# Layer 0's convolution with its products written slot by slot, and ScalarE in place of GpSimd for the wrapped ones

## The chip, the cores and the metric

The kernel runs on one core of one Trainium2 chip. The metric is device time in microseconds from start to end of one execution; the median of the runs before is 3508.59 us.

## The reference, cut to what matters

The program is a two-layer network over 16 sequences of 256 channels and 512 positions. Only the attention of layer 0 is touched: 32 heads of 8 channels, in which the key and the value are both the context, and the query is the normalised input.

```
kv = jnp.einsum('bhil,bhjl->bijhl', k_, v_)
kv_f = jnp.fft.rfft(kv, n=fft_size)
kernel_f = jnp.fft.rfft(ssm_kernel, n=fft_size)
y = jnp.fft.irfft(kv_f * kernel_f, n=fft_size)[..., :L]
out = y + kv * D[None, None, None, :, None]
out = jnp.einsum('bijhl,bhil->bjhl', out, q_)
```

So for each head every product of two of its eight channels is convolved along the positions with that head's kernel, and the results are weighted with the query and summed over i. Since k and v are the same, the product (i, j) is the product (j, i).

## The kernel before

`ssm_attention` holds the positions on the 128 partitions, in `LT` = 4 tiles. The products of a head are kept as diagonals: for a shift d of 0 to 4 (`ND` = 5) the product of channel i with channel i + d, wrapped round at 8. These are 5 x 8 = 40 columns for each of the `B` = 16 sequences, 640 in all. The convolution is a matmul with a Toeplitz strip of the head's kernel; it is done in fp32, and a matmul stands in the trace as two records.

A *round* is one tile `lt` of one head `h`; there are 128. The engines work like this:

- SyncE loads the strip of a head, two buffers.
- ScalarE copies a head's context and query columns to `kw` and `qw`, 12 wide (8, and the first 4 again), so that a shift is an offset (lines 283 to 285). Two buffers each, released by `kw_free` and `qw_free`.
- GpSimd multiplies `kw` with itself shifted and writes `kv` (line 300), four instructions a head. `kv` has two buffers, released by TensorE (`kv_free`).
- TensorE does, for tile `lt`, 2 (lt + 1) matmuls of 320 columns, one half of the sequences after the other, each half into its own PSUM bank of `py` (line 339). There are banks for four rounds; VectorE releases them with `y_free`.
- VectorE multiplies y with the query (lines 365 and 366, each once per half): the *straight* products y(d, i) q(i + d), five slots of eight results, and the *wrapped* ones, y(d, i) q(i) for d of 1 to 3, which belong to the result i + d. These are written into slots of 16 with an offset of d, so that they can run past 8. `terms` has 14 slots of 8 floats for a sequence, two buffers. What the shift leaves free stays zero from a clear at the start (line 391).
- GpSimd folds each 16-wide slot to 8 by adding its halves (line 310).
- VectorE sums the 8 slots of each result (line 372) and writes them into the query's place in `qT`.

The order on each engine is written out by hand. On VectorE it is: the four multiplies of a round, the sum of the round before, release of the bank. The sum waits for the fold (`folded`), and the next multiplies wait for that sum (`out_done`). On GpSimd the products of the next head and the folds of this head alternate. The sum reads a result's eight slots with a step of 8 floats:

```
terms[:, lt % 2, :, 0:SUMMED * HD0].rearrange("p b (k j) -> p b j k", j=HD0), AX.X, ALU.add).then_inc(out_done, 1)
```

Of the kernel before, what the change touches and what calls it, by code (L numbers as in the profile page):

```python
# [19 lines left out]
ALU = mybir.AluOpType  # L20
ACT = mybir.ActivationFunctionType
AX = mybir.AxisListType

P = 128
B, C, L = 16, 256, 512
CT, LT = C // P, L // P
# [84 lines left out]
H0, HD0 = 32, 8  # L111
ND = HD0 // 2 + 1
WRAP = HD0 + ND - 1
NBH = B // 2
COLS = NBH * ND * HD0
WRAPPED = ND - 2
SUMMED = ND + WRAPPED
SLOTS = SUMMED + 2 * WRAPPED
# [127 lines left out]
def ssm_attention(nc, kpad, qT, cT):  # L246


    NB4 = LT * B
    with Stage(nc, "ssm") as st:  # L250
        strip = st.sb("strip", [P, 2, L])
        kw, qw = st.sb("kw", [P, 2, NB4, WRAP]), st.sb("qw", [P, 2, NB4, WRAP])
        kv = st.sb("kv", [P, 2, LT, B * ND * HD0])
        terms = st.sb("terms", [P, 2, B, SLOTS * HD0])
        py = [st.ps(f"y{i}", [P, 512]) for i in range(8)]
        sl, strip_free = st.sems("strip_loaded", 2), st.sem("strip_free")
        kw_done, kw_free, qw_done, qw_free = st.sem("kw_done"), st.sem("kw_free"), st.sem("qw_done"), st.sem("qw_free")
        kv_done, kv_free = st.sem("kv_done"), st.sem("kv_free")
        y_done, y_free, terms_done, folded, out_done, cleared = (
            st.sem(n) for n in ("y_done", "y_free", "terms_done", "folded", "out_done", "cleared"))  # L260
        block = st.block()

        def head(t, h):

            return t[:, :, :, bass.ds(HD0 * h, HD0)].rearrange("p t b c -> p (t b) c")

        @block.sync
        def _(sp):
# [7 lines left out]

        @block.scalar
        def _(act):
            with act.Fori(0, H0 // 2) as g:
                for s in range(2):  # L280
                    h = 2 * g + s
                    for src, dst, free, done in ((cT, kw, kw_free, kw_done), (qT, qw, qw_free, qw_done)):
                        act.wait_ge(free, h + 1)
                        nc.scalar.copy(dst[:, s, :, 0:HD0], head(src, h)).then_inc(done, 1)
                        nc.scalar.copy(dst[:, s, :, HD0:WRAP], head(src, h)[:, :, 0:WRAP - HD0]).then_inc(done, 1)  # L285

        @block.gpsimd
        def _(pool):
            pool.sem_inc(kw_free, 2)

            def products(h, s, t):

                if t == 0:
                    pool.wait_ge(kw_done, 2 * (h + 1))
                    pool.wait_ge(kv_free, h + 1)
                k = kw[:, s, t * B:(t + 1) * B, :]
                a = bass.AP(tensor=k.tensor, offset=k.offset, ap=[list(k.ap[0]), [WRAP, B], [0, ND], [1, HD0]])
                b = bass.AP(tensor=k.tensor, offset=k.offset, ap=[list(k.ap[0]), [WRAP, B], [1, ND], [1, HD0]])
                o = kv[:, s, t, :].rearrange("p (b d i) -> p b d i", d=ND, i=HD0)
                nc.gpsimd.tensor_tensor(o, a, b, ALU.mult).then_inc(kv_done, 1)  # L300
                if t == LT - 1:
                    pool.wait_ge(kv_done, LT * (h + 1))
                    pool.sem_inc(kw_free, 1)

            def fold(h, t):

                pool.wait_ge(terms_done, LT * h + t + 1)
                wide = terms[:, t % 2, :, SUMMED * HD0:].rearrange("p b (k w j) -> p b k w j", w=2, j=HD0)
                out = terms[:, t % 2, :, ND * HD0:SUMMED * HD0].rearrange("p b (k j) -> p b k j", j=HD0)
                nc.gpsimd.tensor_tensor(out, wide[:, :, :, 0, :], wide[:, :, :, 1, :], ALU.add).then_inc(folded, 1)  # L310

            def body(h, s):
                for t in range(LT):
                    products(h + 1, 1 - s, t)
                    fold(h, t)

            for t in range(LT):
                products(0, 0, t)
            body(0, 0)
            with pool.Fori(0, H0 // 2 - 1) as g:  # L320
                body(2 * g + 1, 1)
                body(2 * g + 2, 0)
            for t in range(LT):
                fold(H0 - 1, t)

        @block.tensor
        def _(pe):
            pe.sem_inc(strip_free, 2)
            pe.sem_inc(kv_free, 2)
            with pe.Fori(0, H0 // 2) as g:  # L330
                for s in range(2):
                    h = 2 * g + s
                    pe.wait_ge(sl[s], 16 * (g + 1))
                    for lt in range(LT):
                        pe.wait_ge(kv_done, LT * h + lt + 1)
                        pe.wait_ge(y_free, LT * h + lt + 1)
                        for half in range(2):
                            for mt in range(lt + 1):
                                i = nc.tensor.matmul(py[2 * lt + half][:, 0:COLS],  # L339
                                                     strip[:, s, (lt - mt) * P:(lt - mt + 1) * P],  # L340
                                                     kv[:, s, mt, half * COLS:(half + 1) * COLS],
                                                     start=(mt == 0), stop=(mt == lt))
                        i.then_inc(y_done, 1)
                    pe.wait_ge(y_done, LT * (h + 1))
                    pe.sem_inc(strip_free, 1)
                    pe.sem_inc(kv_free, 1)

        @block.vector
        def _(dve):
            def multiply(h, s, lt):  # L350

                dve.wait_ge(y_done, LT * h + lt + 1)
                if type(h) is not int or LT * h + lt >= 2:
                    dve.wait_ge(out_done, LT * h + lt - 1)
                for half in range(2):
                    y = py[2 * lt + half][:, 0:COLS].rearrange("p (b d i) -> p b d i", d=ND, i=HD0)
                    q = qw[:, s, lt * B + half * NBH:lt * B + (half + 1) * NBH, :]
                    tm = terms[:, lt % 2, half * NBH:(half + 1) * NBH, :]
                    part, width = list(q.ap[0]), SLOTS * HD0
                    shifted = bass.AP(tensor=q.tensor, offset=q.offset, ap=[part, [WRAP, NBH], [1, ND], [1, HD0]])  # L360
                    same = bass.AP(tensor=q.tensor, offset=q.offset, ap=[part, [WRAP, NBH], [0, WRAPPED], [1, HD0]])
                    straight = bass.AP(tensor=tm.tensor, offset=tm.offset, ap=[list(tm.ap[0]), [width, NBH], [HD0, ND], [1, HD0]])
                    wrapped = bass.AP(tensor=tm.tensor, offset=tm.offset + SUMMED * HD0 + 1,
                                      ap=[list(tm.ap[0]), [width, NBH], [2 * HD0 + 1, WRAPPED], [1, HD0]])
                    nc.vector.tensor_tensor(straight, y, shifted, ALU.mult)
                    i = nc.vector.tensor_tensor(wrapped, y[:, :, 1:ND - 1, :], same, ALU.mult)  # L366
                i.then_inc(terms_done, 1)

            def add(h, lt):

                dve.wait_ge(folded, LT * h + lt + 1)
                nc.vector.tensor_reduce(  # L372
                    qT[:, lt, :, bass.ds(HD0 * h, HD0)],
                    terms[:, lt % 2, :, 0:SUMMED * HD0].rearrange("p b (k j) -> p b j k", j=HD0), AX.X, ALU.add).then_inc(out_done, 1)

            def body(h, s, first=False):
                dve.wait_ge(qw_done, 2 * (h + 1))
                for lt in range(LT):
                    multiply(h, s, lt)

                    if lt > 0:
                        add(h, lt - 1)
                    elif not first:
                        add(h - 1, LT - 1)
                    dve.wait_ge(terms_done, LT * h + lt + 1)
                    dve.sem_inc(y_free, 1)  # L386
                dve.sem_inc(qw_free, 1)

            dve.sem_inc(qw_free, 2)
            dve.sem_inc(y_free, LT)  # L390
            nc.vector.memset(terms[:, :, :, :], 0.0).then_inc(cleared, 1)
            dve.wait_ge(cleared, 1)
            body(0, 0, first=True)
            body(1, 1)
            with dve.Fori(1, H0 // 2) as g:
                body(2 * g, 0)
                body(2 * g + 1, 1)
            add(H0 - 1, LT - 1)


# [1555 lines left out]
```

## Time and profile before

| what | value |
|---|---|
| median of three runs | 3508.59 us (3506.92 to 3515.72) |
| span of the profiled execution | 3555.5 us |
| VectorE busy | 2208.1 us, 62% |
| TensorE busy | 2753.8 us, 77% |
| GpSimd busy | 1258.6 us, 35% |
| ScalarE busy | 1178.6 us, 33% |
| sums of the convolution (line 372) | 128 of 2007 ns, 256.8 us |
| multiplies of the convolution (lines 365, 366) | 256 of 486 ns and 256 of 347 ns, 213.1 us |
| matmuls of the convolution (line 339) | 1280 records, 373.0 us busy |

The profile is of one execution. In it an engine is busy while it runs an instruction; the idle time ahead of a group of instructions is given with what ended it (`<-`). Matmuls are pipelined: their starts are measured and their ends modelled, so a row of matmuls is best read from start to start. The profiled execution is 47 us longer than the median of the runs. The convolution takes 102 to 551 us of its span, about an eighth; the layers after it fill the rest.

### The profile page before, as it was taken

Reading aid. Unit: us, or ns where it says so; the run is one execution under the profiler, and the core shown is the slowest. Engines: PE = TensorE matmul, PEld = TensorE weight load, DVE = VectorE, ACT = ScalarE, POOL = GpSimd, SP = SyncE. Lnnn points to the kernel's source line nnn. Section 1 sums busy time; section 2 is a strip of 40 time slices with the busy share of each in tenths; the row PEclk is TensorE's granted clock in tenths of the full one; section 3 lists DMA queues with packets and bytes.
Section 4 is the critical chain, followed back from the end, with each engine's and each line's share of the span. In section 5 each row is a group of like instructions: output and inputs, shape, how many; then the busy total and the mean of one; then the engine's idle time right before and its main releaser. Section 6 shows DMA issues by size and latency. Waiting matters only on the chain. (4 is left out here: it accounts for less than half of the span.)

```text
span 3555.5 us, 49525 instructions
## 1 busy us (share of the span) xinstructions
PE 2753.8 (77%) x13814; PEld 1425.9 (40%) x13814; DVE 2208.1 (62%) x5103; ACT 1178.6 (33%) x1589; POOL 1258.6 (35%) x1338
## 2 busy tenths in 40 slices
PE   5888883378888459999999999999866765777773
PEld 4555552233333213433333333344335553444441
DVE  7899996588888656666656665566426663232331
ACT  5211113533433114444545454444431111111210
POOL 0566660033344131111211111111016664666663
PEclk7999996599999769999999999999987676777876
DMA  4100005100000045433334433443011114888887
GB/s 178 34 21 18 21 15 189 51 1 0 0 0 0 18 92 87 69 60 61 70 62 73 71 63 62 74 67 59 1 39 54 60 54 102 173 171 175 177 176 170
DMA packets 200118, 254.60 MB, mean 72 GB/s; under 512 B 28080, under 2 KB 136880, under 8 KB 199216
## 3 DMA queue, kind: packets, MB, share of 16 engines
q1 hardware_dynamic: 165168, 185.54, 22.9%
q0 software_dynamic: 34816, 67.30, 10.4%
q8 instruction: 81, 1.33, 0.2%
q14 instruction: 53, 0.43, 0.1%
HBM read 174.79 MB, written 85.61 MB: 73 GB/s over the span
## 5 line engine op out<-in xcount | busy, mean ns | idle before, releaser
L1181 DVE TENSOR_REDUCE att_mx<-att_pm 128x1 f32<-128x512 f32 x1024 | 640.2, 683 | 228.6 <-PE att_pm L1351 224.4
L1249 ACT ACTIVATE att_pT<-att_pex 128x1024 f32<-128x1024 f32 x512 | 519.9, 1024 | 496.7 <-PE att_pex L1377 494.9
L1351 PE MATMUL att_pm<-att_ks,att_qs 96*128 96x512 bf16 x1024 | 369.8, 402 | 81.5 <-DVE att_mx L1181 52.9
L1214 POOL TENSOR_TENSOR att_prt<-att_qf,att_prt 128x512 bf16<-128x512 f32 x64 | 74.0, 1156 | 1000.6 <-ACT att_prt L1242 1000.6
L339 PE MATMUL ssm_y<-ssm_kv,ssm_strip 128*128 128x320 f32 x1280 | 373.0, 441 | 64.5 <-DVEq L386 36.8
L1377 PE MATMUL att_pex<-att_qs,att_ks 99*128 99x512 bf16 x1024 | 313.2, 388 | 10.1 <-ACT att_pT L1249 7.4
L339 PEld LDWEIGHTS ssm_y<-ssm_kv,ssm_strip 128*128 128x128 f32 x1280 | 235.3, 191 | 202.0 <-issue 98.7
L1364 PE MATMUL att_pav<-att_pT,att_va 128*32 128x512 f32 x2048 | 251.5, 610 | 18.4 <-issue 18.4
L372 DVE TENSOR_REDUCE qT<-ssm_terms 128x1024 f32 (+1 forms) x128 | 256.8, 2007 | 0.0
L1351 PEld LDWEIGHTS att_pm<-att_ks,att_qs 96*128 96x128 bf16 x1024 | 91.7, 99 | 397.4 <-DVE att_mx L1181 256.0
L1743 POOL DMA_INDIRECT acc<-moe_y,moe_iy x128 | 204.4, 1597 | 52.6 <-issue 51.4
L1505 POOL DMA_INDIRECT slot_table<-route_entry,route_target x192 | 188.0, 979 | 64.5 <-issue 64.5
L300 POOL TENSOR_TENSOR ssm_kv<-ssm_kw 128x640 f32<-128x640 f32 x128 | 160.5, 1255 | 101.1 <-ACT ssm_kw L285 100.9
L310 POOL TENSOR_TENSOR ssm_terms<-ssm_terms 128x384 f32<-128x384 f32 x128 | 127.6, 997 | 161.6 <-DVE ssm_terms L366 161.6
L790 ACT ACTIVATE ffn_th<-ffn_pg,ffn_chalf 128x512 f32<-128x512 f32 x128 | 88.0, 688 | 283.0 <-PE ffn_pv L842 204.7
L842 PE MATMUL ffn_pg<-w1T,ffn_xqT 128*128 128x512 bf16 x512 | 134.2, 385 | 58.1 <-DVE ffn_hm L689 39.0
L1855 PE MATMUL moe_pt<-ident,moe_xg 128*128 128x128 f32 x512 | 90.6, 335 | 110.5 <-DMA moe_xg<-xrows,moe_ix 110.5
L1872 PE MATMUL moe_pd<-moe_wd,moe_h 64*128 64x512 f32 x256 | 162.9, 766 | 13.0 <-DVE moe_h L1819 9.3
L1864 PE MATMUL moe_pu<-moe_xT,moe_wu 128*128 128x256 f32 x512 | 164.2, 476 | 2.7 <-DMA moe_wd<-in_L_ffn_w_down 1.8
L1864 PEld LDWEIGHTS moe_pu<-moe_xT,moe_wu 128*128 128x128 f32 x512 | 115.2, 237 | 84.8 <-issue 61.4
L1377 PEld LDWEIGHTS att_pex<-att_qs,att_ks 99*128 99x128 bf16 x1024 | 99.7, 100 | 104.6 <-ACT att_pT L1249 17.1
L746 POOL TENSOR_TENSOR ffn_pad<-ffn_zero 128x1 f32<-128x1 f32 x128 | 33.5, 262 | 302.2 <-DVE ffn_sc L706 288.1
(269 smaller groups left out, 4598.5 us busy)
## 6 DMA issues: line engine op xcount, KB each, us to landing
qk_parts<-att_prt SPq DMA_DIRECT2D x64, 384.0 KB, 2.5
att_qs<-qk_parts SPq DMA_DIRECT2D x192, 128.0 KB, 4.4
att_ks<-qk_parts SPq DMA_DIRECT2D x192, 128.0 KB, 7.5
moe_wu<-in_L_ffn_w_up SPq DMA_DIRECT2D x64, 256.0 KB
tin_xin<-in_x SPq DMA_DIRECT2D x16, 512.0 KB, 3.3
tin_cin<-in_ctx SPq DMA_DIRECT2D x16, 512.0 KB, 4.1
ssm_strip<-kpad SPq DMA_DIRECT2D x32, 256.0 KB, 3.0
tout_xin<-in_x SPq DMA_DIRECT2D x16, 512.0 KB, 3.4
```

The source lines that it names most:

```text
L300: nc.gpsimd.tensor_tensor(o, a, b, ALU.mult).then_inc(kv_done, 1)
L339: i = nc.tensor.matmul(py[2 * lt + half][:, 0:COLS], strip[:, s, (lt - mt) * P:(lt - mt + 1) * P], kv[:, s, mt, half * COLS:(half + 1) * C ...
L372: nc.vector.tensor_reduce(qT[:, lt, :, bass.ds(HD0 * h, HD0)], terms[:, lt % 2, :, 0:SUMMED * HD0].rearrange("p b (k j) -> p b j k", j=HD0 ...
L1181: nc.vector.tensor_reduce(mx[:, c:c + 1], pm[c % 2][:, :], AX.X, ALU.max).then_inc(S["mx_out"], 1)
L1249: nc.scalar.activation(pT[:, u % 2, h, :, :], pex[h % 2][:, :, :], ACT.Exp, scale=SCALE).then_inc(S["ex_out"], 1)
L1351: nc.tensor.matmul(pm[c % 2][:, :], qs[0:KS, s, j, q * P:(q + 1) * P], ks[0:KS, s, j, :], start=True, stop=True).then_inc(S["mx_mm"], 1)
L1364: mm = nc.tensor.matmul(pav[32 * i:32 * i + 32, :], va[:, s, 2 * half + k, (GH * g + i) * VW:(GH * g + i) * VW + 32], pT[:, half, i, k, :] ...
L1377: mm = nc.tensor.matmul(pex[h % 2][:, k, :], ks[0:KS + PARTS, s, GH * (u // 2) + h, key * P:(key + 1) * P], qs[0:KS + PARTS, s, GH * (u // ...
L1505: nc.gpsimd.indirect_dma_start(out=table[:, :], out_offset=bass.IndirectOffsetOnAxis(ap=target[:, slot, k:k + 1], axis=0), in_=entry[:, sl ...
L1743: nc.gpsimd.indirect_dma_start(out=acc[:, :], out_offset=bass.IndirectOffsetOnAxis(ap=iy[:, s, j:j + 1], axis=0), in_=y[:, s, j, :], in_of ...
L1864: mm = nc.tensor.matmul(pu[s][:, :], wu[:, s, k, :], xT[:, s, k, :], start=(k == 0), stop=(k == LT - 1))
L1872: mm = nc.tensor.matmul(pd[2 * s + j][:, :], h[:, s, j * P:(j + 1) * P], wd[:, s, :], start=True, stop=True)
```

## The change

All of it is in `ssm_attention`.

- The diagonals are stored with the slot innermost: `kv` and y are ordered sequence, i, d in place of sequence, d, i.
- y of a round lies in one PSUM tile of two banks in which each sequence has 64 floats, 40 of them used, so that one instruction can read all 16 sequences. The matmuls are the same in number and size; their output is now eight runs of 40.
- `terms` has, for a sequence, 11 rows (8 results and 3 beyond) of 8 slots. VectorE does two multiplies a round: the straight ones write rows of five neighbouring floats; the wrapped ones write slot 4 + d of row i + d, each nine floats behind the last.
- Rows 8 to 10 hold what runs past the end. ScalarE copies them to the rows 0 to 2, three small copies a round (`place`). Nothing is added, the target slots were free. GpSimd's fold and the clear at the start go.
- The sum reads eight neighbouring floats.
- The semaphore `terms_done` also releases y to TensorE, and `y_free` goes.

```diff
-        terms = st.sb("terms", [P, 2, B, SLOTS * HD0])
-        py = [st.ps(f"y{i}", [P, 512]) for i in range(8)]
+        terms = st.sb("terms", [P, 2, B, TB])
+        py = [st.ps(f"y{i}", [P, B, PAD]) for i in range(LT)]
...
+            def place(h, t):
+
+                act.wait_ge(terms_done, LT + LT * h + t + 1)
+                tm = terms[:, t % 2, :, :]
+                for d in range(1, WRAPPED + 1):
+                    at_d = ND - 1 + d
+                    i = nc.scalar.copy(view(tm, at_d, (TB, B), (SL, d)), view(tm, HD0 * SL + at_d, (TB, B), (SL, d)))
+                i.then_inc(placed, 1)
+
+            def body(h, s, last=False):
+                place(h, 0)
+                if not last:
+                    extend(cT, kw, kw_free, kw_done, h + 2, s)
+                for t in range(1, LT):
+                    place(h, t)
+                if not last:
+                    extend(qT, qw, qw_free, qw_done, h + 2, s)
...
-                pool.wait_ge(terms_done, LT * h + t + 1)
-                wide = terms[:, t % 2, :, SUMMED * HD0:].rearrange("p b (k w j) -> p b k w j", w=2, j=HD0)
-                out = terms[:, t % 2, :, ND * HD0:SUMMED * HD0].rearrange("p b (k j) -> p b k j", j=HD0)
-                nc.gpsimd.tensor_tensor(out, wide[:, :, :, 0, :], wide[:, :, :, 1, :], ALU.add).then_inc(folded, 1)
...
+            with pool.Fori(0, H0 // 2) as g:
+                for s in range(2):
+                    for t in range(LT):
+                        products(2 * g + s, s, t)
...
-                        pe.wait_ge(y_free, LT * h + lt + 1)
+                        pe.wait_ge(terms_done, LT * h + lt + 1)
                         for half in range(2):
                             for mt in range(lt + 1):
-                                i = nc.tensor.matmul(py[2 * lt + half][:, 0:COLS],
+                                i = nc.tensor.matmul(py[lt][:, half * NBH:(half + 1) * NBH, 0:ND * HD0],
...
-                    nc.vector.tensor_tensor(straight, y, shifted, ALU.mult)
-                    i = nc.vector.tensor_tensor(wrapped, y[:, :, 1:ND - 1, :], same, ALU.mult)
-                i.then_inc(terms_done, 1)
+                y, q, tm = py[lt][:, :, :], qw[:, s, lt * B:(lt + 1) * B, :], terms[:, lt % 2, :, :]
+                nc.vector.tensor_tensor(view(tm, 0, (TB, B), (SL, HD0), (1, ND)),
+                                        view(y, 0, (PAD, B), (ND, HD0), (1, ND)),
+                                        view(q, 0, (WRAP, B), (1, HD0), (1, ND)), ALU.mult)
+                nc.vector.tensor_tensor(view(tm, SL + ND, (TB, B), (SL, HD0), (SL + 1, WRAPPED)),
+                                        view(y, 1, (PAD, B), (ND, HD0), (1, WRAPPED)),
+                                        view(q, 0, (WRAP, B), (1, HD0), (0, WRAPPED)), ALU.mult).then_inc(terms_done, 1)
...
-                dve.wait_ge(folded, LT * h + lt + 1)
+                dve.wait_ge(placed, LT * h + lt + 1)
                 nc.vector.tensor_reduce(
                     qT[:, lt, :, bass.ds(HD0 * h, HD0)],
-                    terms[:, lt % 2, :, 0:SUMMED * HD0].rearrange("p b (k j) -> p b j k", j=HD0), AX.X, ALU.add).then_inc(out_done, 1)
+                    view(terms[:, lt % 2, :, :], 0, (TB, B), (SL, HD0), (1, SL)), AX.X, ALU.add).then_inc(out_done, 1)
...
-            nc.vector.memset(terms[:, :, :, :], 0.0).then_inc(cleared, 1)
```

VectorE, one round inside the loop over heads, before (a row is a line, an operation, what it writes and reads, and its shape; ISA and REGISTER_ALU rows set registers for the waits and addresses):

```order
L365 TENSOR_TENSOR ssm_terms<-ssm_y,ssm_qw 128x8x40
L366 TENSOR_TENSOR ssm_terms<-ssm_y,ssm_qw 128x8x3x8
L365 TENSOR_TENSOR ssm_terms<-ssm_y,ssm_qw 128x8x40
L366 TENSOR_TENSOR ssm_terms<-ssm_y,ssm_qw 128x8x3x8
L371 ISA
L372 ISA
L372 TENSOR_REDUCE qT<-ssm_terms 128x16x8
L352 REGISTER_ALU
```

The same round of the same engine now:

```order
L372 TENSOR_TENSOR ssm_terms<-ssm_y,ssm_qw 128x16x8x5
L375 TENSOR_TENSOR ssm_terms<-ssm_y,ssm_qw 128x16x8x3
L381 ISA
L382 ISA
L382 TENSOR_REDUCE qT<-ssm_terms 128x16x8
L368 REGISTER_ALU
```

Four multiplies for half the sequences each have become two for all of them; the sum stands where it stood.

ScalarE, one head inside its loop, before:

```order
L284 COPY ssm_kw<-X 128x64x8
L285 COPY ssm_kw<-X 128x64x4
L284 REGISTER_ALU
L284 COPY ssm_qw<-qT 128x64x8
L285 COPY ssm_qw<-qT 128x64x4
```

ScalarE, the first half of one head inside its loop, now:

```order
L298 COPY ssm_terms<-ssm_terms 128x16
L298 COPY ssm_terms<-ssm_terms 128x16x2
L298 COPY ssm_terms<-ssm_terms 128x16x3
L288 REGISTER_ALU
L289 ISA
L289 COPY ssm_kw<-X 128x64x8
L290 COPY ssm_kw<-X 128x64x4
L294 REGISTER_ALU
L298 COPY ssm_terms<-ssm_terms 128x16
L298 COPY ssm_terms<-ssm_terms 128x16x2
L298 COPY ssm_terms<-ssm_terms 128x16x3
```

The placing of the first tile stands ahead of the context's extension, that of the other three behind it; after the last of them comes the query's extension. Both are now those of two heads ahead. The first two heads are extended before the loop.

## Rows read from the trace of the kernel before

**Rows 1.** Busy time by stretches of the stage; PEclk is the granted clock.

```profile
core 0: us, PE busy (x) PEld busy (x) DVE busy (x) ACT busy (x) POOL busy (x), PEclk, DMA share, GB/s
...
300.00:400.00 100.00, 85.57 (x296) 53.56 (x294) 97.41 (x146) 13.76 (x32) 64.53 (x59) 1.00 0.06 18
400.00:500.00 100.00, 84.52 (x291) 52.47 (x290) 97.33 (x146) 12.27 (x28) 64.42 (x60) 1.00 0.07 21
```

**Rows 2.** Groups of instructions, 96 to 552 us, costliest first.

```profile
line engine op names shapes xcount | busy us, mean ns | idle before us <-releasers
L339 PE MATMUL ssm_y<-ssm_kv,ssm_strip 128*128 128x320 f32 x1280 | 373.0, 441 | 64.5 <-DVEq L386 36.8 <-POOL ssm_kv L300 19.0 <-PE ssm_y L339 8.7
L372 DVE TENSOR_REDUCE qT<-ssm_terms 128x1024 f32 (+1 forms) x128 | 256.8, 2007 | 0.0
L300 POOL TENSOR_TENSOR ssm_kv<-ssm_kw 128x640 f32<-128x640 f32 x128 | 160.5, 1255 | 101.1 <-ACT ssm_kw L285 100.9 <-POOL ssm_kv L300 0.2
L310 POOL TENSOR_TENSOR ssm_terms<-ssm_terms 128x384 f32<-128x384 f32 x128 | 127.6, 997 | 161.6 <-DVE ssm_terms L366 161.6
L365 DVE TENSOR_TENSOR ssm_terms<-ssm_y,ssm_qw 128x320 f32<-128x320 f32 x256 | 124.3, 486 | 16.7 <-PE ssm_y L339 5.1
L366 DVE TENSOR_TENSOR ssm_terms<-ssm_y,ssm_qw 128x192 f32<-128x192 f32 x256 | 88.8, 347 | 0.0
...
L284 ACT COPY ssm_qw<-qT 128x512 f32 x32 | 19.8, 619 | 359.6 <-DVEq L387 359.6
L285 ACT COPY ssm_qw<-qT 128x256 f32 x32 | 12.8, 400 | 0.0
L391 DVE MEMSET ssm_terms<- 128x3584 f32 x1 | 3.0, 3045 | 1.8 <-issue 1.8
```

**Rows 3.** Order of time on VectorE, one round and its neighbours.

```profile
start us, us, engine line op out<-in xcount [idle before <-releaser]
...
302.78 1.99 DVE L372 TENSOR_REDUCE qT<-ssm_terms 128x1024 f32 x1
304.88 0.49 DVE L365 TENSOR_TENSOR ssm_terms<-ssm_y,ssm_qw 128x320 f32<-128x320 f32 x1
305.29 0.35 DVE L366 TENSOR_TENSOR ssm_terms<-ssm_y,ssm_qw 128x192 f32<-128x192 f32 x1
305.55 0.48 DVE L365 TENSOR_TENSOR ssm_terms<-ssm_y,ssm_qw 128x320 f32<-128x320 f32 x1
305.95 0.35 DVE L366 TENSOR_TENSOR ssm_terms<-ssm_y,ssm_qw 128x192 f32<-128x192 f32 x1
306.22 2.00 DVE L372 TENSOR_REDUCE qT<-ssm_terms 128x1024 f32 x1
```

**Rows 4.** Order of time on TensorE, 300 to 333 us.

```profile
304.77 1.32 PE L339 MATMUL ssm_y<-ssm_kv,ssm_strip 128*128 128x320 f32 x4 [0.54 <-PE ssm_y L339]
...
318.97 3.66 PE L339 MATMUL ssm_y<-ssm_kv,ssm_strip 128*128 128x320 f32 x12 [1.02 <-POOL ssm_kv L300]
323.68 8.00 PE L339 MATMUL ssm_y<-ssm_kv,ssm_strip 128*128 128x320 f32 x28 [1.05 <-DVEq L386]
332.22 1.04 PE L339 MATMUL ssm_y<-ssm_kv,ssm_strip 128*128 128x320 f32 x3 [0.54 <-PE ssm_y L339]
```

**Rows 5.** Nearest rows: a sum over neighbours, and a small ScalarE instruction.

```profile
L694 DVE TENSOR_REDUCE ffn_amj<-ffn_hm 128x1 f32<-128x512 f32 x128 | 87.1, 681 | 1.1
...
95.86 0.20 ACT L216 ACTIVATE tin_rs<-tin_ve 128x2 f32<-128x2 f32 x1 [1.87 <-DVE tin_ve L180]
```

**Rows 6.** Order of time at the two ends of the stage.

```profile
105.62 13.65 PE L339 MATMUL ssm_y<-ssm_kv,ssm_strip 128*128 128x320 f32 x40 [5.40 <-POOL ssm_kv L300]
...
119.82 2.39 PE L339 MATMUL ssm_y<-ssm_kv,ssm_strip 128*128 128x320 f32 x8 [0.54 <-PE ssm_y L339]
...
546.57 3.88 DVE L372 TENSOR_REDUCE qT<-ssm_terms 128x1024 f32 x2
551.49 1.99 ACT L424 COPY tout_qs<-qT 128x1024 f32 x2 [31.04 <-PEq L428]
```

More of the change, by code:

```diff
@@ L249, in ssm_attention @@
     NB4 = LT * B
+    PAD = 64
+    JW = HD0 + WRAPPED
+    SL = ND + WRAPPED
+    TB = JW * SL
     with Stage(nc, "ssm") as st:
@@ L258, in ssm_attention @@
         kv_done, kv_free = st.sem("kv_done"), st.sem("kv_free")
-        y_done, y_free, terms_done, folded, out_done, cleared = (
-            st.sem(n) for n in ("y_done", "y_free", "terms_done", "folded", "out_done", "cleared"))
+        y_done, terms_done, placed, out_done = (st.sem(n) for n in ("y_done", "terms_done", "placed", "out_done"))
         block = st.block()
@@ L265, in head, with view @@
             return t[:, :, :, bass.ds(HD0 * h, HD0)].rearrange("p t b c -> p (t b) c")
+        def view(t, offset, *dims):
+            return bass.AP(tensor=t.tensor, offset=t.offset + offset, ap=[list(t.ap[0]), *[list(d) for d in dims]])
         @block.sync
@@ L278, in _, with extend @@
         def _(act):
[L279 to L285, printed above, removed]
+            def extend(src, dst, free, done, h, s):
+                act.wait_ge(free, h + 1)
+                nc.scalar.copy(dst[:, s, :, 0:HD0], head(src, h)).then_inc(done, 1)
+                nc.scalar.copy(dst[:, s, :, HD0:WRAP], head(src, h)[:, :, 0:WRAP - HD0]).then_inc(done, 1)
+            def place(h, t):
[13 more added lines that the diff above has]
+                    extend(qT, qw, qw_free, qw_done, h + 2, s)
+            for h in range(2):
+                extend(cT, kw, kw_free, kw_done, h, h)
+                extend(qT, qw, qw_free, qw_done, h, h)
+            with act.Fori(0, H0 // 2 - 1) as g:
+                body(2 * g, 0)
+                body(2 * g + 1, 1)
+            body(H0 - 2, 0, last=True)
+            body(H0 - 1, 1, last=True)
         @block.gpsimd
@@ L296, in products @@
                 k = kw[:, s, t * B:(t + 1) * B, :]
-                a = bass.AP(tensor=k.tensor, offset=k.offset, ap=[list(k.ap[0]), [WRAP, B], [0, ND], [1, HD0]])
-                b = bass.AP(tensor=k.tensor, offset=k.offset, ap=[list(k.ap[0]), [WRAP, B], [1, ND], [1, HD0]])
-                o = kv[:, s, t, :].rearrange("p (b d i) -> p b d i", d=ND, i=HD0)
+                a = view(k, 0, (WRAP, B), (1, HD0), (0, ND))
+                b = view(k, 0, (WRAP, B), (1, HD0), (1, ND))
+                o = kv[:, s, t, :].rearrange("p (b i d) -> p b i d", d=ND, i=HD0)
                 nc.gpsimd.tensor_tensor(o, a, b, ALU.mult).then_inc(kv_done, 1)
@@ L303, in products @@
                     pool.sem_inc(kw_free, 1)
-            def fold(h, t):
-                pool.wait_ge(terms_done, LT * h + t + 1)
-                wide = terms[:, t % 2, :, SUMMED * HD0:].rearrange("p b (k w j) -> p b k w j", w=2, j=HD0)
-                out = terms[:, t % 2, :, ND * HD0:SUMMED * HD0].rearrange("p b (k j) -> p b k j", j=HD0)
-                nc.gpsimd.tensor_tensor(out, wide[:, :, :, 0, :], wide[:, :, :, 1, :], ALU.add).then_inc(folded, 1)
[L312 to L324, printed above, removed]
+            with pool.Fori(0, H0 // 2) as g:
+                for s in range(2):
+                    for t in range(LT):
+                        products(2 * g + s, s, t)
         @block.tensor
@@ L354, in multiply @@
                     dve.wait_ge(out_done, LT * h + lt - 1)
[L355 to L364, printed above, removed]
-                    nc.vector.tensor_tensor(straight, y, shifted, ALU.mult)
-                    i = nc.vector.tensor_tensor(wrapped, y[:, :, 1:ND - 1, :], same, ALU.mult)
@@ L384, in body @@
                         add(h - 1, LT - 1)
-                    dve.wait_ge(terms_done, LT * h + lt + 1)
-                    dve.sem_inc(y_free, 1)
+                dve.wait_ge(terms_done, LT + LT * (h + 1))
                 dve.sem_inc(qw_free, 1)
             dve.sem_inc(qw_free, 2)
-            dve.sem_inc(y_free, LT)
-            nc.vector.memset(terms[:, :, :, :], 0.0).then_inc(cleared, 1)
-            dve.wait_ge(cleared, 1)
+            dve.sem_inc(terms_done, LT)
             body(0, 0, first=True)
```

## The prediction

> **What bounds the kernel now.** I read the convolution stage of layer 0 alone, since the change touches nothing else; the next stage begins at 551.49 us of the span [rows 6]. First the busy time by stretches [rows 1]: in each 100 us between 300 and 500 us VectorE is busy 97 us, TensorE about 85 us at a granted clock of 1.00, GpSimd 64 us, ScalarE 12 to 14 us. VectorE is the bound. The groups of the stage [rows 2] say the same from the other side: the three VectorE groups wait for nearly nothing (idle 0.0, 16.7 and 0.0 us in 450 us), while TensorE's matmuls wait 36.8 us for VectorE and GpSimd's fold 161.6 us for it.
>
> One round (one tile of 128 positions of one head) is read from the order of time on VectorE [rows 3]: the four multiplies start 0.41, 0.26, 0.40 and 0.27 us apart, each a little before the one ahead has ended, and the sum is followed by the next multiply 2.10 us after its own start. That is 3.44 us, and four rounds are 13.7 us a head. The last matmuls of a head and the first of the next stand just as far apart in TensorE's rows: 332.22 less 318.97 us is 13.25, and 318.97 less 304.77 is 14.20, so 13.73 on average [rows 4].
>
> What TensorE could do if nobody held it is in the same rows: the rounds of a head have 4, 8, 12 and 16 matmul records. Where the first two run on, they take 3.66 us; the last two take 8.00 us; between heads it waits 0.54 us for its own last matmul [rows 4]. That is **12.2 us a head**, 1.53 us below VectorE's 13.73. So the most that a lighter VectorE can give is 31 heads times 1.53, some 47 us (the first head is already TensorE's, see below).
>
> **What each part costs.** The two multiply rows give a line: 486 ns for 320 elements and 347 ns for 192 [rows 2], so 1.086 ns for an element and 139 ns fixed. The sum takes 2007 ns for 1024 elements [rows 2], which on the same fixed part is 1.82 ns for an element. A sum over 512 neighbouring floats takes 681 ns [rows 5], so it lies on the multiplies' line (139 + 512 x 1.086 = 695). The old sum reads its eight addends 32 bytes apart, and I take the difference, 0.74 ns an element, as the price of hopping.
>
> *The sum* now reads eight neighbouring floats: 681 + 512 x 1.086 = 1237 ns. If the price was not that of hopping, it stays at 2007; these are the two ends, and I take 1237, since the 512-float row is the only other sum of any length and lies on the line.
>
> *The first multiply* handles 640 elements in one instruction: 139 + 640 x 1.086 = 834 ns, with all operands in runs of five. If runs of five were as dear as hops, 139 + 640 x 1.82 = 1304 ns. The old multiplies ran at the full rate in runs of eight, and five is nearer to eight than to one, so I take 834, up to 900.
>
> *The second multiply* has 384 elements and writes each of them nine floats from the last: between 139 + 384 x 1.086 = 556 ns and 139 + 384 x 1.82 = 838 ns. The write pattern is that of the old sum's read, so I take 838.
>
> The Trainium skill, "Vector Engine (DVE) Microarchitecture Reference", section "Measured stream behaviour on trn2", speaks against this change here: a destination alone that steps by 24 words at every element cost 2.50 ns a column there, more than a source that hops (1.73). By that figure the second multiply would be an estimated 139 + 384 x 2.50 = 1099 ns, a head on VectorE 12.4 us instead of the 11.4 below, and the time some 3469 instead of 3460. No row here shows a stepping destination; for a source the trace has 1.82.
>
> *Overlap.* Multiplies start 0.08 to 0.09 us before the one ahead ends, and the sum costs 0.11 us beyond its duration [rows 3], because the next multiply waits for it. That wait stays.
>
> *The round*: (0.834 - 0.09) + (0.838 - 0.08) + (1.237 + 0.11) = 2.85 us, or **11.4 us a head** on VectorE; 10.3 with a second multiply at the full rate, 11.7 with the first at 900 ns. All three are under 12.2, so TensorE becomes the bound.
>
> *The fold on GpSimd* goes (128 instructions of 997 ns, [rows 2]). It ran beside VectorE's next multiplies, nobody waited for it (the sum's idle time is 0.0), so the time gained is nothing; but GpSimd now runs the products of a head without waiting for a round. Before, TensorE waited 19.0 us in all for products (5.4 us of it at the very start) [rows 2, 6], since the products stood behind a fold. Four products of 1255 ns are 5.0 us a head against 12.2, started as soon as TensorE has released the slot, a whole head ahead. The products' own new order (rows of five with one operand held) may cost more: even at twice 1255 ns they would be 10 us, still hidden.
>
> *The placing on ScalarE* is new: three copies a round of 16, 32 and 48 elements, in place of the fold, between a multiply and its sum. A ScalarE instruction of two elements takes 0.20 us, and one of 512 takes 0.62, so one of 48 lies near 0.24 [rows 2, 5]: 0.7 us a round, and 2.7 us a head. The head extensions take 2 x (0.62 + 0.40) = 2.0 us a head there already [rows 2]. They now stand in ScalarE's queue behind the placing of a tile. At worst a placing starts behind an extension of 1.0 us and ends 1.7 us after its multiplies. The sum that needs it is issued only after the sum before it and the next pair of multiplies, 1.35 + 1.50 = 2.85 us later, so it is hidden. Nothing else waits behind ScalarE: the extensions are for two heads ahead.
>
> *The clear of the terms* (3.0 us, once, [rows 2]) stood before the first multiply, which waits for TensorE anyway: nothing. The buffer release for TensorE comes from the multiply itself and not from a step behind the sum's issue: at most 0.1 us a round, off the path now. No DMA is added or moved, SP's queue stays.
>
> *The sum of it.* TensorE starts the second head at 119.82 us, and the first is one unbroken row of 40 matmuls, which stays [rows 6]. 31 heads x 12.2 - 0.54 ends its last matmul at 497.5 us. Behind it stand two multiplies (1.5), the sum of the round before (1.35), and the last sum (1.24): some 4.2 us, so VectorE ends at 501.7. Before it ended at 546.57 + 3.88 = 550.45 us [rows 6]. That is 48.7 us less, and what follows begins on a barrier and is unchanged. The profiled execution has a span of 3555.5 us, 47 us above the median 3508.59 of the runs; the stage's gain is a difference at clock 1.00 throughout [rows 1], so I carry it over as it is: 3508.6 - 48.7 = **3460 us**.
>
> **Rivals.**
> *The multiplies cost more, and VectorE stays the bound.* Break-even is 12.2 / 4 = 3.05 us a round, only 0.20 us above my 2.85. With the first multiply halfway between its ends (1.07 us) the round is 3.08, a head 12.3, and the time 3508.6 - 31 x 1.4 = 3465; with both multiplies at the hopping price it is 3.32, a head 13.3, and the time 3495. For it: no row shows runs of five or a stepping destination. Against: the runs of eight cost nothing visible. The stretch is 3465 to 3495, its middle about 3478.
> *The sum gets no cheaper.* Its price may lie in the 128 separate results (5.9 ns for each more than the line) rather than in the hops; the trace has no other sum with many results. Then a round with full-rate multiplies is 0.744 + 0.476 + 2.12 = 3.34 us, a head 13.36, and the time 3497. With the second multiply at its hopping price it is 3.62, a head 14.5, and the time 3508.6 + 31 x 0.76 = 3532, **slower than before**: this is the side where the change spends more on writing scattered than it saves. It decides from a sum above about 1.82 us.
> *TensorE's output now has gaps*: eight runs of 40 floats, 64 apart, where it was one run of 320. At the price of a hop (0.74 ns) for eight hops a matmul it is 6 ns of 286 (8.00 us / 28) and nothing. The gain is gone when each of the 40 records takes 38 ns more (1.53 / 40).
> The Trainium skill, "PSUM — Partial Sum Buffer", section "Specifications", says that any pattern that is not contiguous slows matmuls significantly. No row here has such an output. Were each column to pay the ratio 1.82 / 1.086 seen on VectorE, 40 x 286 ns would grow by 7.7 us a head to 19.9 us, and the time to 3700 us.
> *ScalarE's placing turns into the wait.* It would have to take above 2.85 us a round, four times the small copies' rows; then a head is near 13.7 and the time unchanged.
>
> **How the numbers follow.** Forecast (TensorE bound) 0.60; multiplies dearer 0.24; sum no cheaper 0.09 (0.04 without and 0.05 with the scattered write's price); gaps in the output 0.04; placing 0.03. The predicted time is the forecast's, 3460. The range goes from 3450 (the 12.2 us taken 0.3 us too high) to 3492, nearly the end of the second case: 0.60 and most of 0.24. A measurement here can tell about 0.3%, some 10 us: faster 0.60 + 0.24 + 0.02 = 0.86, within 0.3% 0.02 + 0.03 = 0.05, slower 0.05 + 0.04 = 0.09.
>
> **What would show it.** Right: sums near 1.24 us; second multiplies near 0.84; VectorE idle before the first multiply of some rounds until TensorE; TensorE's heads 12.2 us apart, the last 28 records of one in 8.0 us; small ScalarE copies near 0.2 us that no sum waits for; the stage's end near 502 us. Wrong: sums near 2.0 us, VectorE without idle time and heads above 12.4 us, longer rows of matmuls, or sums that wait for ScalarE.

## The result, and the profile after

The median goes from 3507.76 us (four runs) to 3449.61 us (four runs, 3447.52 to 3461.70): a ratio of 0.9841, with a 95% interval of 0.9821 to 0.9861. That is 58 us less, where the prediction had 48.7 us less and 3460 us. Its range, 3450 to 3492 us, was reckoned from a median of 3508.59 us before; on that base the measured ratio gives 3453 us, close to the lower end.

The profiled executions differ by more, 3555.5 against 3445.8 us. The convolution stage accounts for 62 us of that. The other 48 us lie in a stretch of the expert stage that the change does not touch: it took 400 us, from 2600 to 3000 us, in the profile of before, and 352 us in the profile of after. The two stretches (us, then busy us and counts of TensorE, its weight loads, VectorE, ScalarE and GpSimd, the granted clock, the share and rate of the DMAs), before and after:

```profile
2600.00:3000.00 400.00, 247.74 (x1300) 189.04 (x1300) 214.09 (x1264) 64.59 (x144) 211.65 (x257) 0.73 0.18 58
```

```profile
2538.00:2890.00 352.00, 228.79 (x1294) 167.82 (x1295) 215.93 (x1262) 65.45 (x144) 211.62 (x257) 0.80 0.21 65
```

The counts are the same within a few records, and the granted clock was 0.73 on average in the first and 0.80 in the second; what else made the first longer is not shown. So the medians and the stage are compared here, not the two spans.

The groups of the stage after the change (line, engine, operation, names, shapes, count, busy us, mean ns, idle time ahead and what ended it), which answer to [rows 2]:

```profile
L355 PE MATMUL ssm_y<-ssm_kv,ssm_strip 128*128 128x320 f32 x1280 | 355.0, 437 | 29.7 <-issue 15.7 <-PE ssm_y L355 8.7 <-DMA ssm_strip<-kpad 5.4
...
L332 POOL TENSOR_TENSOR ssm_kv<-ssm_kw 128x640 f32<-128x640 f32 x128 | 156.5, 1255 | 307.7 <-PEq L362 207.1 <-ACT ssm_kw L290 100.3 <-POOL ssm_kv L332 0.3
L382 DVE TENSOR_REDUCE qT<-ssm_terms 128x1024 f32 (+1 forms) x128 | 152.2, 1190 | 0.0
L375 DVE TENSOR_TENSOR ssm_terms<-ssm_y,ssm_qw 128x384 f32<-128x384 f32 x128 | 108.1, 845 | 0.0
L372 DVE TENSOR_TENSOR ssm_terms<-ssm_y,ssm_qw 128x640 f32<-128x640 f32 x128 | 107.5, 840 | 52.8 <-PE ssm_y L355 45.0
L298 ACT COPY ssm_terms<-ssm_terms 128x16 f32<-128x16 f32 (+2 forms) x384 | 71.4, 251 | 261.2 <-DVE ssm_terms L375 261.2
```

The sum takes 1190 ns where it took 2007, the two wide multiplies 840 and 845 ns. VectorE now waits 52.8 us, 45.0 of it for the matmuls; TensorE waits for no multiply at all. The scattered copies on ScalarE are there (251 ns each), and the sum's idle time is 0.0: no sum waits for them. GpSimd's fold is gone, and GpSimd waits 207.1 us for TensorE to release a slot.

The order of time on TensorE, which answers to [rows 4] (start us, duration us, instruction, and the idle time before it):

```profile
297.00 11.01 PE L355 MATMUL ssm_y<-ssm_kv,ssm_strip 128*128 128x320 f32 x40 [1.02 <-issue]
308.55 11.01 PE L355 MATMUL ssm_y<-ssm_kv,ssm_strip 128*128 128x320 f32 x40 [0.54 <-PE ssm_y L355]
320.62 11.01 PE L355 MATMUL ssm_y<-ssm_kv,ssm_strip 128*128 128x320 f32 x40 [1.07 <-issue]
```

A whole head is one unbroken row of 40 records in 11.01 us, and the pauses between heads are 0.54 and 1.02 to 1.07 us by turns. From 297.00 to 320.62 us stand two heads: 11.81 us each, against 13.73.

The order of time on VectorE over three rounds, which answers to [rows 3]:

```profile
301.40 0.84 DVE L372 TENSOR_TENSOR ssm_terms<-ssm_y,ssm_qw 128x640 f32<-128x640 f32 x1
302.14 0.84 DVE L375 TENSOR_TENSOR ssm_terms<-ssm_y,ssm_qw 128x384 f32<-128x384 f32 x1
302.82 1.19 DVE L382 TENSOR_REDUCE qT<-ssm_terms 128x1024 f32 x1
304.11 0.84 DVE L372 TENSOR_TENSOR ssm_terms<-ssm_y,ssm_qw 128x640 f32<-128x640 f32 x1
304.86 0.83 DVE L375 TENSOR_TENSOR ssm_terms<-ssm_y,ssm_qw 128x384 f32<-128x384 f32 x1
305.53 1.19 DVE L382 TENSOR_REDUCE qT<-ssm_terms 128x1024 f32 x1
308.05 0.84 DVE L372 TENSOR_TENSOR ssm_terms<-ssm_y,ssm_qw 128x640 f32<-128x640 f32 x1 [1.32 <-PE ssm_y L355]
```

Two rounds that wait for nobody are 2.71 us apart in their first multiplies (301.40 and 304.11): 0.74 + 0.68 + 1.29. The next round waits 1.32 us for TensorE. The end of the stage, which answers to [rows 6]:

```profile
473.75 11.01 PE L355 MATMUL ssm_y<-ssm_kv,ssm_strip 128*128 128x320 f32 x40 [0.54 <-PE ssm_y L355]
...
486.21 2.32 DVE L382 TENSOR_REDUCE qT<-ssm_terms 128x1024 f32 x2
...
489.54 1.99 ACT L431 COPY tout_qs<-qT 128x1024 f32 x2 [2.58 <-PEq L435]
```

The last matmul row ends at 473.75 + 11.01 = 484.76 us, the last sum at 488.53, and the next stage starts at 489.54, where it started at 551.49.

### The profile page after: what moved, and what is told of

It reads as the page before. It is cut to its first block and busy times, and to the rows that moved or that the text cites. A ratio compares the mean times of both kernels' runs of the same rounds, so it can differ in the third digit from the quotient of the medians.

```text
span 3445.8 us, 49439 instructions
## 1 busy us (share of the span) xinstructions
PE 2717.2 (79%) x13814; PEld 1410.0 (41%) x13814; DVE 2116.3 (61%) x4846; ACT 1246.7 (36%) x1973; POOL 1134.1 (33%) x1210
## 5 line engine op out<-in xcount | busy, mean ns | idle before, releaser
L355 PE MATMUL ssm_y<-ssm_kv,ssm_strip 128*128 128x320 f32 x1280 | 355.0, 437 | 29.7 <-issue 15.7
L355 PEld LDWEIGHTS ssm_y<-ssm_kv,ssm_strip 128*128 128x128 f32 x1280 | 242.2, 191 | 142.4 <-issue 41.2
L332 POOL TENSOR_TENSOR ssm_kv<-ssm_kw 128x640 f32<-128x640 f32 x128 | 156.5, 1255 | 307.7 <-PEq L362 207.1
L298 ACT COPY ssm_terms<-ssm_terms 128x16 f32<-128x16 f32 (+2 forms) x384 | 71.4, 251 | 261.2 <-DVE ssm_terms L375 261.2
L382 DVE TENSOR_REDUCE qT<-ssm_terms 128x1024 f32 (+1 forms) x128 | 152.2, 1190 | 0.0
L372 DVE TENSOR_TENSOR ssm_terms<-ssm_y,ssm_qw 128x640 f32<-128x640 f32 x128 | 107.5, 840 | 52.8 <-PE ssm_y L355 45.0
```

What stands on the lines that cost most here:

```text
L355: i = nc.tensor.matmul(py[lt][:, half * NBH:(half + 1) * NBH, 0:ND * HD0], strip[:, s, (lt - mt) * P:(lt - mt + 1) * P], kv[:, s, mt, half ...
L382: nc.vector.tensor_reduce(qT[:, lt, :, bass.ds(HD0 * h, HD0)], view(terms[:, lt % 2, :, :], 0, (TB, B), (SL, HD0), (1, SL)), AX.X, ALU.add ...
```

## The experiments

There were eight kernels. The theory was: the old sum was dear because it hopped; the change made it cheap, at the cost of a scattered write, and so VectorE handed the bound to TensorE, whose own pauses now set the time. The rivals: the price lies in the number of results; the gain comes from fewer instructions; something else than TensorE (ScalarE's copies, GpSimd's products, VectorE) is the bound now.

### e1: the sum hops again

```diff
-                    view(terms[:, lt % 2, :, :], 0, (TB, B), (SL, HD0), (1, SL)), AX.X, ALU.add)
+                    view(terms[:, lt % 2, :, :], 0, (TB, B), (1, SL), (SL, HD0)), AX.X, ALU.add)
```

> The changed kernel, with one edit: the sum still takes 8 x 128 elements into 128 results, but its innermost step is 8 floats instead of 1 (it adds rows instead of slots, so what it computes is changed). If the price of the old sum was that of hopping, the sum goes from 1.19 us back to about 2.0 us, a round on VectorE is 0.74 + 0.68 + 2.10 = 3.52 us, a head 14.1 us in place of 11.8, and the time 3449.6 + 31 x 2.3 = 3521 us, slower than the kernel before the change. If the price lay in the 128 separate results, or in another property of the old tile, the sum stays near 1.19 us and the time near 3450.

Measured: 3525.39 us; the ratio to the kernel before is 1.0056 (1.0039 to 1.0073). The groups:

```profile
L355 PE MATMUL ssm_y<-ssm_kv,ssm_strip 128*128 128x320 f32 x1280 | 374.9, 442 | 70.1 <-DVE ssm_terms L375 39.5 <-issue 14.6 <-PE ssm_y L355 8.6
L382 DVE TENSOR_REDUCE qT<-ssm_terms 128x1024 f32 (+1 forms) x128 | 253.4, 1980 | 0.0
...
L375 DVE TENSOR_TENSOR ssm_terms<-ssm_y,ssm_qw 128x384 f32<-128x384 f32 x128 | 107.1, 837 | 0.0
```

With the same 1024 elements and the same 128 results, the step alone takes the sum from 1190 to 1980 ns, and TensorE waits for the multiplies again (39.5 us). The price is that of the hops; the count of results is ruled out. This is also the prediction's slower rival made real: a kernel with the scattered write and the hopping sum is slower than before, by 0.6%.

### e2: the second multiply writes neighbours

```diff
-                nc.vector.tensor_tensor(view(tm, SL + ND, (TB, B), (SL, HD0), (SL + 1, WRAPPED)),
+                nc.vector.tensor_tensor(view(tm, SL + ND, (TB, B), (SL, HD0), (1, WRAPPED)),
...
+            nc.vector.memset(terms[:, :, :, :], 0.0).then_inc(cleared, 1)
+            dve.wait_ge(cleared, 1)
```

> The changed kernel, with the second multiply writing its 384 elements in runs of three neighbouring floats instead of nine floats apart (the wrapped products land in wrong slots; the terms are cleared once at the start so that nothing unset is read). If the scattered write is what makes it 845 ns, it falls to about 139 + 384 x 1.086 = 556 ns; if its operands (one repeated, one in runs of three) are to blame, it stays near 845. If TensorE is the bound, the time stays at 3450 us in either case; if VectorE still set the pace, 128 x 0.29 = 37 us would go, to 3413.

Measured: 3446.15 us; ratio to before 0.9835 (0.9815 to 0.9856), which lies within the interval of the change. Its multiplies:

```profile
L373 DVE TENSOR_TENSOR ssm_terms<-ssm_y,ssm_qw 128x640 f32<-128x640 f32 x128 | 107.4, 839 | 73.2 <-PE ssm_y L356 66.7
...
L376 DVE TENSOR_TENSOR ssm_terms<-ssm_y,ssm_qw 128x384 f32<-128x384 f32 x128 | 69.9, 546 | 0.0
```

It falls from 845 to 546 ns with the same operands, so the scattered write alone costs 0.78 ns an element, much as the hopping read does. The time hardly moves. The order of time shows how much a round really loses:

```profile
433.55 0.55 DVE L376 TENSOR_TENSOR ssm_terms<-ssm_y,ssm_qw 128x384 f32<-128x384 f32 x1
434.01 1.21 DVE L383 TENSOR_REDUCE qT<-ssm_terms 128x1024 f32 x1
```

The sum starts 0.46 us after the second multiply where it was 0.68, so 0.22 us a round and not 0.30: the shorter multiply overlaps less with the sum. Of these 128 x 0.22 = 28 us, some 20 turn up as idle time ahead of the first multiply (73.2 us where it was 52.8), and 2.4 go into sums of 1209 ns in place of 1190; why those are longer is open. VectorE is not the bound.

### e3: the wide multiplies alone

```diff
-        py = [st.ps(f"y{i}", [P, 512]) for i in range(8)]
+        py = [st.ps(f"y{i}", [P, B, PAD]) for i in range(LT)]
...
-                for half in range(2):
...
+                nc.vector.tensor_tensor(view(tm, 0, (width, B), (HD0, ND), (1, HD0)),
+                                        view(y, 0, (PAD, B), (HD0, ND), (1, HD0)),
+                                        view(q, 0, (WRAP, B), (1, ND), (1, HD0)), ALU.mult)
+                i = nc.vector.tensor_tensor(view(tm, SUMMED * HD0 + 1, (width, B), (2 * HD0 + 1, WRAPPED), (1, HD0)),
+                                            view(y, HD0, (PAD, B), (HD0, WRAPPED), (1, HD0)),
+                                            view(q, 0, (WRAP, B), (0, WRAPPED), (1, HD0)), ALU.mult)
```

> The kernel before, with one part of the change alone: y in one padded tile of PSUM and two wide multiplies a round in place of four; the order of the products, the fold on GpSimd and the hopping sum stay. Two instructions fewer a round save two fixed parts: four starts of 1.34 us together become 0.74 + 0.48 = 1.22 us, so 0.12 us a round, 128 x 0.12 = 15 us, and about 3492 us. If the fixed part is hidden behind the instruction ahead, or the gaps in PSUM cost something, no change: 3508.

Measured: 3494.01 us; ratio to before 0.9953 (0.9934 to 0.9972), so 13 us between the medians. One round and the start of the next on VectorE:

```profile
302.13 0.82 DVE L362 TENSOR_TENSOR ssm_terms<-ssm_y,ssm_qw 128x640 f32<-128x640 f32 x1
302.87 0.55 DVE L365 TENSOR_TENSOR ssm_terms<-ssm_y,ssm_qw 128x384 f32<-128x384 f32 x1
303.33 2.00 DVE L373 TENSOR_REDUCE qT<-ssm_terms 128x1024 f32 x1
305.45 0.82 DVE L362 TENSOR_TENSOR ssm_terms<-ssm_y,ssm_qw 128x640 f32<-128x640 f32 x1
```

A round is 3.32 us (305.45 less 302.13) in place of 3.44. While VectorE is the bound, two instructions fewer are worth 0.12 us a round, on their own about a quarter of the gain. That is less than half of two fixed parts of 139 ns, since each instruction starts before the one ahead has ended.

### e4: the neighbouring sum alone

```diff
-                    terms[:, lt % 2, :, 0:SUMMED * HD0].rearrange("p b (k j) -> p b j k", j=HD0), AX.X, ALU.add)
+                    terms[:, lt % 2, :, 0:SUMMED * HD0].rearrange("p b (k j) -> p b k j", j=HD0), AX.X, ALU.add)
```

> The kernel before, with one edit: the sum reads eight neighbouring floats of the old tile in place of eight that lie 8 apart (so it adds the wrong eight; counts and sizes stay). If the sum's read alone carries the gain, the sum takes 1.19 us, a round on VectorE 1.34 + 1.29 = 2.63 us, a head 10.5, TensorE is the bound at 11.8 to 12.2 us a head, and the time is 3450 to 3462 us, the same as the whole change. If the fold on GpSimd then holds the sums back (0.99 us behind a product of 1.26 us), VectorE waits for GpSimd and the time lies between 3462 and 3508.

Measured: 3448.64 us; ratio to before 0.9828 (0.9809 to 0.9846), the same as the whole change. TensorE in it, and its sums:

```profile
296.63 11.00 PE L339 MATMUL ssm_y<-ssm_kv,ssm_strip 128*128 128x320 f32 x40 [1.02 <-POOL ssm_kv L300]
308.18 11.00 PE L339 MATMUL ssm_y<-ssm_kv,ssm_strip 128*128 128x320 f32 x40 [0.54 <-PE ssm_y L339]
320.25 11.00 PE L339 MATMUL ssm_y<-ssm_kv,ssm_strip 128*128 128x320 f32 x40 [1.07 <-POOL ssm_kv L300]
```

```profile
L372 DVE TENSOR_REDUCE qT<-ssm_terms 128x1024 f32 (+1 forms) x128 | 154.7, 1209 | 0.0
```

The heads are as in the changed kernel, 40 records in 11.00 us, though four multiplies, the fold on GpSimd and the unbroken output of 320 columns are all still there. The sum's read alone is enough for the whole gain, since TensorE caps it in both kernels; the rest of the change serves to make that read possible with the right addends. (The 13 us of e3 do not come on top.) Two more readings follow. The fold did no harm: the sums are 1209 ns long and none waits (0.0). And the gaps in TensorE's output cost nothing: 11.01 us with them, 11.00 without.

### e5: TensorE without the pause between heads

```diff
-                    sp.wait_ge(strip_free, 2 * g + s + 1)
+                    sp.wait_ge(y_done, LT * (2 * g + s + 1))
...
-                    pool.wait_ge(kv_free, h + 1)
+                    pool.wait_ge(y_done, LT * (h + 1))
...
-            pe.sem_inc(strip_free, 2)
-            pe.sem_inc(kv_free, 2)
+            pe.sem_inc(y_done, 2 * LT)
...
-                    pe.wait_ge(y_done, LT * (h + 1))
-                    pe.sem_inc(strip_free, 1)
-                    pe.sem_inc(kv_free, 1)
...
-                dve.wait_ge(y_done, LT * h + lt + 1)
+                dve.wait_ge(y_done, 2 * LT + LT * h + lt + 1)
```

> The changed kernel, with TensorE no longer waiting at the end of a head for its own last matmul before it releases the strip and the products: SyncE and GpSimd wait on the count of finished rounds instead. In the changed kernel 40 matmul records take 11.01 us and the pauses between heads are 0.54 and 1.07 us by turns, 11.8 us a head. If the pauses come from that wait, they shrink to some 0.1 to 0.3 us, a head takes 11.1 to 11.3 us, still above VectorE's 10.85, and the time falls by 31 x 0.6 = 19 us to about 3431. If the pauses are the loop's own branch and register work, or the strip's load, little changes: 3445 to 3450.

Measured: 3414.51 us; ratio to before 0.9741 (0.9716 to 0.9766). TensorE in it:

```profile
289.73 42.69 PE L354 MATMUL ssm_y<-ssm_kv,ssm_strip 128*128 128x320 f32 x158
```

One row of 158 records in 42.69 us, 0.27 us each and no pause at all: 10.8 us a head. The medians are 35 us apart from the changed kernel's, where 19 were expected. A head is shorter by 11.81 - 10.81 = 1.0 us and not by 0.6, so 31 us: both pauses go as a whole (0.80 us on average, the 1.05 at the loop's turn too), and so does the running out of each row's last record, which lasts 437 ns where the next record could start after 270. The other 4 us between the medians are within the noise of the two. This is the fastest kernel here that computes the whole result.

### e6: less work on TensorE

```diff
-                            for mt in range(lt + 1):
+                            for mt in range(min(lt + 1, LT - 1)):
```

> The changed kernel with less work on TensorE: the last tile of each head leaves out one of its four matmuls a half, so 36 records a head instead of 40 (part of the convolution is left out). If TensorE is the bound, a head loses 4 x 0.269 = 1.08 us and would be 10.7, below VectorE's 4 x 2.71 = 10.85; so VectorE takes over at 10.85, and the time falls by 31 x 0.95 = 29 us to about 3420. If something else holds the rounds (ScalarE's placing, GpSimd's products, VectorE itself), the time stays at 3450.

Measured: 3422.70 us; ratio to before 0.9758 (0.9735 to 0.9782), about as expected. With less work on TensorE alone the time falls by 27 us, so TensorE was the bound of the changed kernel. The stretch from 300 to 400 us of the changed kernel, of e6 and of e5 (columns as above):

```profile
300.00:400.00 100.00, 93.66 (x342) 64.13 (x341) 89.09 (x104) 32.97 (x136) 40.38 (x34) 1.00 0.08 21
```

```profile
300.00:400.00 100.00, 92.10 (x335) 62.63 (x334) 96.73 (x112) 35.44 (x147) 46.55 (x39) 1.00 0.10 26
```

```profile
300.00:400.00 100.00, 100.00 (x373) 70.63 (x372) 96.72 (x112) 35.43 (x147) 45.82 (x38) 1.00 0.08 25
```

In e6 and e5 VectorE is busy 96.7 us of 100, its most with the wait of a multiply for the sum ahead of it; in the changed kernel it was 89.1. Its first multiply waits equally little in both (e6, then e5), and all its waits for TensorE lie before 150 us of the span:

```profile
L372 DVE TENSOR_TENSOR ssm_terms<-ssm_y,ssm_qw 128x640 f32<-128x640 f32 x128 | 107.5, 840 | 21.7 <-PE ssm_y L355 10.7
```

```profile
L368 DVE TENSOR_TENSOR ssm_terms<-ssm_y,ssm_qw 128x640 f32<-128x640 f32 x128 | 107.6, 840 | 21.5 <-PE ssm_y L354 10.5
```

The 8 us of 100 in which TensorE is idle in e6 are no slack, but its own pauses, as the 6 us in the changed kernel. The last row of matmuls of e6 and its last sums:

```profile
440.44 9.93 PE L355 MATMUL ssm_y<-ssm_kv,ssm_strip 128*128 128x320 f32 x36 [0.54 <-PE ssm_y L355]
...
455.14 2.31 DVE L382 TENSOR_REDUCE qT<-ssm_terms 128x1024 f32 x2
```

36 records take 9.93 us, and with pauses of 0.54 and some 1.04 us by turns a head is 10.7 us on TensorE, against 10.8 on VectorE. VectorE falls behind a little with every head: its last sum ends 457.45 - 450.37 = 7.1 us after the last matmul, where it was 3.8 in the changed kernel. So VectorE takes over in e6, but by a hair.

### e7: the same release in the kernel before

The edit is that of e5, made in the kernel before.

> The kernel before, with the release of strip and products taken off TensorE's own wait at the end of a head, as in e5, and nothing else. TensorE's pauses between heads (0.54 and about 1.05 us) go here too. If VectorE alone set the pace of the kernel before, at 13.73 us a head, the time stays at 3508 us and TensorE only waits longer for VectorE; the 35 us that the same edit gave in e5 then exist only since the change. If TensorE's pauses were part of the pace before, it falls, by up to 25 us.

Measured: 3507.89 us; ratio to before 0.9995 (0.9978 to 1.0011): nothing. TensorE in it:

```profile
307.33 2.39 PE L338 MATMUL ssm_y<-ssm_kv,ssm_strip 128*128 128x320 f32 x8 [1.24 <-DVEq L382]
310.79 9.07 PE L338 MATMUL ssm_y<-ssm_kv,ssm_strip 128*128 128x320 f32 x32 [1.07 <-DVEq L382]
321.08 2.39 PE L338 MATMUL ssm_y<-ssm_kv,ssm_strip 128*128 128x320 f32 x8 [1.22 <-DVEq L382]
```

The pauses between heads are gone (32 records in one row, across a head's end), and a wait for VectorE stands in their place. So TensorE was not the bound before, and an edit worth 35 us after the change is worth nothing without it.

### e8: e5 with the lighter second multiply

The edits are those of e5 and e2 together.

> e5 with the lighter second multiply of e2 (546 in place of 845 ns; the wrapped products land in wrong slots and the terms are cleared once). It tells which engine bounds e5, whose heads take 10.8 us on TensorE (40 x 0.27) while VectorE's four rounds take 4 x 2.71 = 10.85. If TensorE does, the time stays at 3414 us, within 3 us, and VectorE gets idle time; if VectorE does, it falls by what lies between the two, a few us at most, too; more than 10 us would mean that the matmuls themselves are held by something else.

Measured: 3412.00 us; ratio to before 0.9721 (0.9692 to 0.9750), not to be told from e5. Its groups:

```profile
L355 PE MATMUL ssm_y<-ssm_kv,ssm_strip 128*128 128x320 f32 x1280 | 347.8, 435 | 5.3 <-POOL ssm_kv L333 5.3
...
L369 DVE TENSOR_TENSOR ssm_terms<-ssm_y,ssm_qw 128x640 f32<-128x640 f32 x128 | 107.4, 839 | 42.9 <-PE ssm_y L355 35.0
```

VectorE's first multiply now waits 35.0 us for TensorE, where it waited 10.5 in e5, and TensorE is as busy as in e5 (347.8 against 346.4 us, without a pause in either). The last sums of e5 and of e8:

```profile
455.12 2.31 DVE L378 TENSOR_REDUCE qT<-ssm_terms 128x1024 f32 x2
```

```profile
454.58 2.34 DVE L379 TENSOR_REDUCE qT<-ssm_terms 128x1024 f32 x2
```

They end at 457.43 and 456.92 us. So in e5 both engines are at their limit, TensorE with 40 x 0.27 us a head and VectorE with four rounds of 2.71: to lighten VectorE alone gives half a microsecond.

## Why the prediction was right, and where it was off

**The bound before**: right. e7 shows it, and e3 prices it: each 0.12 us off VectorE's round came off the time.

**The sum**: 1190 ns measured, 1237 predicted. The reason, hopping, is shown by e1.

**The multiplies**: 840 measured for 834 predicted, and 845 for 838. Runs of five cost next to nothing: the same 640 elements in runs of eight take 825 ns in e3. The scattered write costs as much for an element as the scattered read (e2). The 2.50 ns a column that the Trainium skill gives for a destination that steps by 24 words ("Vector Engine (DVE) Microarchitecture Reference", "Measured stream behaviour on trn2") did not come about with a step of nine floats: (845 - 139) / 384 = 1.84 ns.

**The round on VectorE**: 2.71 us measured, 2.85 predicted; some 10.8 us a head, under TensorE's. Of the 0.14 us, 0.08 are the second multiply's overlap: the sum starts 0.16 us before its end (302.14 + 0.84 against 302.82), where the prediction took 0.08 from the shorter multiply of before. The rest is the sum.

**ScalarE's placing**: hidden, as said. Three copies take 0.56 us in a row, less than the 0.7 predicted:

```profile
303.01 0.56 ACT L298 COPY ssm_terms<-ssm_terms 128x16 f32<-128x16 f32 x3 [1.34 <-DVE ssm_terms L375]
```

They begin 0.2 us after the start of the sum of the round before (302.82 us), and their own sum starts at 305.53.

**Gaps in TensorE's output**: this rival falls. 11.01 us with gaps and 11.00 without (e4). The rule of the Trainium skill's "PSUM — Partial Sum Buffer", "Specifications", that any pattern that is not contiguous slows matmuls significantly, is not borne out for runs of 40 floats.

**TensorE's head, the step that was mis-sized**: 12.2 us predicted, 11.81 measured. 31 x 0.39 = 12 us of the stage's 62 were missed here. The 12.2 was the sum of 3.66, 8.00 and 0.54 us [rows 4]. The first two were too long. They were rows of a kernel in which TensorE was held, and short waits between rounds are merged into such rows: twelve records in the stream of a head of the change (the last of it, where a view happens to begin) take 3.39 us, the twelve of before 3.66.

```profile
469.81 3.39 PE L355 MATMUL ssm_y<-ssm_kv,ssm_strip 128*128 128x320 f32 x12
```

The end of a row is modelled too, and where two rows are added that stand in one stream, it counts twice (a record lasts 437 ns in the rows, and the next starts 270 ns after it). Together that is 11.66 - 11.01 = 0.65 us. The pause was too short, by 0.26 on average: every second one is 1.05 us and not 0.54. That the two errors partly cancel is luck. The low end of the range allowed for a head 0.3 us shorter, and it was 0.39.

**GpSimd's products**: wrong in the reason. The prediction put 19.0 us of TensorE's waits down to products that stood behind a fold, and so left the longer pause of every second head out of the 12.2 us. In the changed kernel GpSimd makes the products of a head in one go, and those for the head that starts at 320.62 us are done by 308.40 + 4.89 = 313.29:

```profile
308.40 4.89 POOL L332 TENSOR_TENSOR ssm_kv<-ssm_kw 128x640 f32<-128x640 f32 x4 [7.14 <-PEq L362]
```

The waits of 1.02 to 1.07 us at every second head are still there, now with the releaser "issue", 15.7 us in all. They stand where the loop over pairs of heads turns, and e5 removes them though it keeps the loop. How much of the 0.5 us more than at the other heads is the loop's own work, exposed by the drained queue, was not tried apart.

**The tail**: 3.8 us measured from the last matmul to the last sum, 4.2 predicted. Nearly all the rest of the way from 48.7 to 62 us in the stage is TensorE's head.

Of the rivals, the dear sum fell by e1 and the gaps by e4; the dearer multiplies and the placing fell by the rows of the changed kernel.

## What to carry to other kernels

A VectorE sum over a short axis pays for the step of its innermost axis: put the summed axis innermost when the terms are written, and compare what the scattered write costs, since here it costs the same for each element. When an engine gives up the bound, read the next engine's rate from rows in which it was not held, and then look at what it waits for on its own account: a wait at the end of a loop body that only serves to release buffers was free before and worth 35 us after. Counting finished rounds on a semaphore that exists already, and letting the others wait for a count, does the same release without holding the queue.

## What the runs showed of the hardware that was not expected

- TensorE's wait for its own last matmul at the end of a head left a pause of 0.54 us between the two heads of a loop body, and of 1.02 to 1.07 us where the loop turns. In e5, without that wait, both are zero, the loop's turn included (158 records at 0.27 us each).
- An output in eight runs of 40 floats, 64 apart, costs TensorE nothing against one run of 320: 40 records take 11.01 us with it and 11.00 without (e4).
- The scattered write and the scattered read of 4-byte elements cost VectorE about the same, 0.78 and 0.77 ns an element ((845 - 546) / 384 in e2, (1980 - 1190) / 1024 in e1).
